# Turning softmax probabilities by VectorE blocks and SBUF-to-SBUF transfers in place of TensorE transposes

## The edit

Scores now take every fourth row of a graph as a chunk (`c::ROWCH`). VectorE transposes the probabilities in 32x32 blocks inside SBUF, in two instructions per step. Sixteen DMAs per step, issued by SP, move the blocks to their partitions in `probT`. The product with the values, and the residual, are done at s-4 in place of s-2, so `x2` has five buffers and `val` four. The order of steps alternates the second layer of graph g with the first layer of graph g+6. The scores' banks are free as soon as the exponentials are done. The copies to `probT` by ScalarE and VectorE are gone, the exponentials are interleaved with ScalarE's other work, and SP's loop is unrolled. The first stage isn't touched.

```diff
+        LAG = 6
+        order = [(0, g) for g in range(LAG)]
+        for g in range(GRAPHS):
+            order += [(L, i) for L, i in ((1, g), (0, g + LAG)) if i < GRAPHS]
...
+            def moved(t):
+
+                sp.wait_ge(S["tp"], 2 * t + 2)
+                reached(sp, "out", t - 2)
+                for f in range(4):
+                    for b in range(4):
+                        sp.dma_start(probT[f * 32:(f + 1) * 32, t % 2, :, b * 128:(b + 1) * 128],
+                                     turned_p[b * 32:(b + 1) * 32, t % 2, f::4, :]).then_inc(s_pr[t % 4], 16)
...
+            for s in range(T + DEPTH + 2):
+                if on(s - 2):
+                    moved(s - 2)
+                if turn_of(s - DEPTH - 1):
+                    store(graph_of(s - DEPTH - 1))
...
-                if on(base, Z):
-
-                    for half, s_norm in enumerate(("pna", "pnb")):
-                        reached(pe, s_norm, base, Z)
-                        for c in range(ROWCH):
-                            last = transpose(b_f[:, half * 512 + c * 128:half * 512 + (c + 1) * 128],
-                                             prob[:, Z % 2, c, half * 128:(half + 1) * 128], ident[:, :])
-                        last.then_inc(S["pt"], 1)
...
+                if on(V):
+                    reached(pe, "val", V)
+                    pe.wait_ge(s_pr[V % 4], READS * 16 * (V // 4 + 1))
+                    mm(b_u[0:N, :], val[:, V % 4, 0:N], probT[:, V % 2, 0, :], start=False, stop=False)
+                    mm(b_u[0:N, :], val[:, V % 4, N:2 * N], probT[:, V % 2, 1, :], start=False,
+                       stop=True).then_inc(S["out"], 1)
+                if on(Y):
+                    reached(pe, "key", Y)
+                    reached(pe, "exp", Y - 1)
                     for c in range(ROWCH):
-                        last = mm(b_f[:, c * NPOOL:(c + 1) * NPOOL], x2[0:N + 1, Y % 4, c * 128:(c + 1) * 128],
+                        last = mm(b_f[:, c * NPOOL:(c + 1) * NPOOL],
+                                  x2[0:N + 1, Y % XB, c::ROWCH],
                                   key[:, Y % 2, :], start=True, stop=True)
                     last.then_inc(S["f"], 1)
...
+                def turned_blocks(half, s_norm):
+
+                    reached(dve, s_norm, Z)
+                    V.transpose(turned_p[:, Z % 2, 4 * half:4 * half + 4, :].rearrange("p f (x c) -> p f c x", c=ROWCH),
+                                prob[:, Z % 2, :, half * 128:(half + 1) * 128].rearrange("p c (f x) -> p f c x", f=4)).then_inc(S["tp"], 1)
...
+                if on(Z):
+                    reached(dve, "exp", Z)
+                    V.reciprocal(rinv[:, Z % 2, :], rsum[:, Z % 2, :]).then_inc(S["rinv"], 1)
+                if on(X):
+                    reached(dve, "x2p", X)
+                    reached(dve, "out", X - XB)
+                    TT(x2[0:N, X % XB, :], b_c[0:N, :], w[layer(X)]["b2"][:, :], ALU.add).then_inc(S["x2"], 1)
+                if on(Z):
+                    reached(dve, "rinv", Z)
                     TT(prob[:, Z % 2, :, 128:256], prob[:, Z % 2, :, 128:256],
                        rinv[:, Z % 2, :].unsqueeze(2).to_broadcast([128, ROWCH, 128]), ALU.mult).then_inc(S["pnb"], 1)
...
+                    if Z >= 2:
+                        dve.wait_ge(s_pr[(Z - 2) % 4], READS * 16 * ((Z - 2) // 4 + 1))
+                    turned_blocks(1, "pnb")
+                    turned_blocks(0, "pna")
+                if on(O):
...
+                    reached(dve, "out", O)
+                    STT(xs[:, slot(O), :], b_u[0:N, :], w[layer(O)]["ushift"][:, :], xs[:, slot(O), :],
+                        ALU.add, ALU.add).then_inc(S["x"], 1)
+                if on(Y):
+                    reached(dve, "f", Y)
+                    reached(dve, "exp", Y - 2)
                     reduce(nmax[:, Y % 2, :], b_f[:, :].rearrange("p (k m) -> p k m", m=NPOOL), AX.X, ALU.max,
                            negate=True).then_inc(S["nmax"], 1)
```

More of the change, by code:

```diff
@@ L171, in build @@
                           wo=sb(f"wo_{L}", N, HID), col=sb(f"col_{L}", N, 8)))
-        SLOTS = 8
+        SLOTS, XB = 8, 5
         hw, hwo = sb("hw", N, SLOTS, HID), sb("hwo", N, 4, HID)
@@ L176, in build @@
         xs = sb("xs", N, SLOTS, DIN)
-        h, aggT, h1, x2 = sb("h", N, 2, DIN), sb("aggT", 128, 2, NC * N), sb("h1", HID, 2, N), sb("x2", 128, 4, DIN)
+        h, aggT, h1, x2 = sb("h", N, 2, DIN), sb("aggT", 128, 2, NC * N), sb("h1", HID, 2, N), sb("x2", 128, XB, DIN)
         phi, gp = sb("phi", HID, 2, NPOOL), sb("gp", HID, 2, NPOOL)
-        key, val = sb("key", N + 1, 2, NPOOL), sb("val", 128, 2, 2 * N)
+        turned_p = sb("turned_p", 128, 2, 8, DIN // 4)
+        key, val = sb("key", N + 1, 2, NPOOL), sb("val", 128, 4, 2 * N)
         prob, probT = sb("prob", 128, 2, ROWCH, NPOOL), sb("probT", 128, 2, 2, DIN)
@@ L196, in build @@
             pnegm pssq prstd ph phT phTs phw phws
-            stats lnr h agg aggT hw1p hw1 h1p h1 x2p x2 phip phi gpp gp keyp key valp val f nmax exp rinv pna pnb pt pta ptb out x"""
+            stats lnr h agg aggT hw1p hw1 h1p h1 x2p x2 phip phi gpp gp keyp key valp val f nmax exp rinv pna pnb tp out x"""
         S = {n: sem(n) for n in names.split()}
@@ L202, in build @@
         s_hwo = [sem(f"hwo{i}") for i in range(4)]
+        s_pr = [sem(f"pr{i}") for i in range(4)]
         hw_dram = nc.dram_tensor("hw_dram", (GRAPHS, N, HID), F32, kind="Internal").ap()
@@ L254, in bank, with graph_of, on, turn_of @@
             return 0 if graph < BESIDE and graph % 2 == 0 else 512
+        LAG = 6
+        order = [(0, g) for g in range(LAG)]
+        for g in range(GRAPHS):
+            order += [(L, i) for L, i in ((1, g), (0, g + LAG)) if i < GRAPHS]
+        first_step = {g: t for t, (L, g) in enumerate(order) if L == 0}
+        seconds = list(itertools.accumulate(L for L, _ in order))
+        DEPTH, READS = 4, 16
         def layer(t):
-            return (t % 8) // 4
+            return order[t][0]
+        def graph_of(t):
+            return order[t][1]
         def slot(t):
-            return ((t % 16) // 8) * 4 + t % 4
+            return order[t][1] % SLOTS
         def second(t):
[L264 to L278, removed]
+            return seconds[t] - 1
+        def on(t):
+            return 0 <= t < T
+        def turn_of(t):
+            return on(t) and layer(t) == 1
+        def reached(eng, s, t):
+            if t >= 0:
+                eng.wait_ge(S[s], t + 1)
         @block.sync
@@ new lines, in store, with reload, reload_hw @@
+            def store(g):
+                sp.wait_ge(S["x"], order.index((1, g)) + 1)
+                sp.dma_start(out[g], xs[:, g % SLOTS, :]).then_inc(s_out[g % SLOTS], 16)
+            def reload(g):
+                sp.wait_ge(s_out[g % SLOTS], 16 * (g // SLOTS) + 16)
+                sp.dma_start(xs[:, g % SLOTS, :], ins["x"][g + SLOTS]).then_inc(s_in[g % SLOTS], 16)
+            def reload_hw(g):
+                reached(sp, "h1p", first_step[g])
+                sp.dma_start(hw[:, g % SLOTS, :], hw_dram[g + SLOTS]).then_inc(s_hw[g % SLOTS], 16)
@@ L340, in _ @@
+            for s in range(T + DEPTH + 2):
[3 more added lines that the diff above has]
+                    store(graph_of(s - DEPTH - 1))
+                if on(s - 1) and layer(s - 1) == 0 and graph_of(s - 1) + SLOTS < GRAPHS:
+                    reload_hw(graph_of(s - 1))
+                if turn_of(s - DEPTH - 2) and graph_of(s - DEPTH - 2) + SLOTS < GRAPHS:
+                    reload(graph_of(s - DEPTH - 2))
             for b in range(SLOTS):
-                store(EIGHTS - 1, b)
@@ L342, in _ @@
-            for b in range(SLOTS):
-                sp.wait_ge(s_out[b], 16 * EIGHTS)
+                sp.wait_ge(s_out[b], 16 * (GRAPHS // SLOTS))
         @block.tensor
@@ L517, in _, with step @@
             pe.wait_ge(S["phws"], GRAPHS)
[L519 to L525, removed]
+            def step(s):
+                X, Y, Z, V = s, s - 1, s - 2, s - DEPTH
+                if turn_of(X):
+                    reached(pe, "h", second(X))
+                    reached(pe, "phi", Y - 1)
@@ L526, in step @@
                     for c in range(NC):
-                        last = transpose(b_a[:, c * N:(c + 1) * N], h[:, X % 2, c * 128:(c + 1) * 128], ident[0:N, 0:N])
+                        last = transpose(b_a[:, c * N:(c + 1) * N], h[:, second(X) % 2, c * 128:(c + 1) * 128], ident[0:N, 0:N])
                     last.then_inc(S["agg"], 1)
[L529 to L533, removed]
+                elif on(X):
+                    pe.wait_ge(s_hw[slot(X)], 16 * (graph_of(X) // SLOTS) + 16)
+                    reached(pe, "key", Y - 1)
+                    mm(b_h[0:HID, 0:N], hw[:, slot(X), :], U[:, :], start=True, stop=True).then_inc(S["h1p"], 1)
@@ L534, in step @@
+                if on(Y):
+                    reached(pe, "x2", Y)
+                    reached(pe, "gp", Y - 1)
```

(234 more changed lines are left out.)

## What the kernel has to compute

```python
agg = jnp.einsum('vn,bvd->bnd', U, features)
h = jax.nn.relu(agg @ W1 + b1)
x = h @ W2 + b2
g_x = _maxpool2(_pw_conv(x, g_w, g_b)).transpose(0, 2, 1)      # 256 x 128 a graph
theta_x = _pw_conv(x, th_w, th_b).transpose(0, 2, 1)           # 512 x 128
phi_x = _maxpool2(_pw_conv(x, ph_w, ph_b))                     # 128 x 256
f = jnp.einsum('blc,bcm->blm', theta_x, phi_x)                 # 512 x 256
f_div_C = jax.nn.softmax(f, axis=-1)
y = jnp.einsum('blm,bmc->blc', f_div_C, g_x).transpose(0, 2, 1)
...                                                            # wo, batch norm: w_y
z = w_y + x
return jnp.einsum('nv,bvd->bnd', U, z) + z
...
x = x + layer(relu(layernorm(x)))                              # twice, L0 and L1
```

## The kernel as it stood

| | |
|---|---|
| median of 3 runs | 3664.23 us (3663.91 to 3667.8) |
| profiled execution, its time and its span | 3666.82 us, 3665.0 us |
| TensorE matmul busy | 3249.0 us (89%) |
| VectorE busy | 2525.0 us (69%) |
| ScalarE busy | 1552.9 us (42%) |
| GpSimd busy | 790.9 us (22%) |
| 16 DMA engines, main queue | 11.3% |
| from 1200 to 3660 us: TensorE, VectorE, ScalarE, GpSimd | 2456.51, 1509.40, 1095.52, 487.45 us |
| TensorE clock granted, up to 1200 us and after | 0.76 and 1.00 of full speed |

### Its profile

One profiled execution on the slowest core, in us unless ns is written; L12 is line 12 of the kernel. 1 busy time (PEld: TensorE's weight loads), 2 busy tenths in 40 slices (PEclk: granted clock), 3 DMA queues, 4 the chain that ended last, 5 costly groups with the idle time before them and its releaser, 6 DMA issues.

```text
span 3665.0 us, 54709 instructions
## 1 busy us (share of the span) xinstructions
PE 3249.0 (89%) x14446; PEld 2121.7 (58%) x14446; DVE 2525.0 (69%) x10221; ACT 1552.9 (42%) x4659; POOL 790.9 (22%) x2145
## 2 busy tenths in 40 slices
PE   5777956766544999999999999999999999999999
PEld 4666833433332666666666666666666666666665
DVE  6887699999996666666666666666666666666665
ACT  4777611111141444444444444444444444444444
POOL 1222123333331122111212111211121221122111
PEclk9999667667655999999999999999999999999999
DMA  3222200000010010111101111011110111101010
GB/s 102 84 85 85 75 12 1 1 1 1 5 43 17 22 28 22 31 37 31 28 22 31 31 37 28 22 28 31 34 34 22 29 28 32 40 22 28 22 34 17
DMA packets 93598, 117.32 MB, mean 32 GB/s; under 512 B 13887, under 2 KB 46723, under 8 KB 93299
## 3 DMA queue, kind: packets, MB, share of 16 engines
q1 hardware_dynamic: 93299, 113.89, 11.3%
HBM read 74.53 MB, written 39.32 MB: 31 GB/s over the span
## 4 chain that ended last, share of the span: by engine, by line
PE 72%; DVE 21%; ACT 4%; issue 3%; SPq 0%; DVEq 0%; DMA 0%; POOL 0%; ACTq 0%; POOLq 0%
PE ps_f L597 12%; PE ps_f L576 6%; PE ps_c L582 6%; PE ps_e L533 6%; PE ps_a L554 6%; PE ps_u L604 6%; PE ps_u L606 6%; PE ps_u L563 6%; PE ps_h L569 4%; PE ps_h L540 3%; PE ps_w L588 3%; PE ps_a L527 1%; DVE sb_hist L1262 1%; DVE sb_w_b L1253 1%; PE ps_f L362 1%
## 5 line engine op out<-in xcount | busy, mean ns | idle before, releaser
L916 POOL TENSOR_TENSOR sb_prob<-sb_prob,sb_rinv 128x512 f32<-128x512 f32 x256 | 331.1, 1293 | 2012.6 <-DVE sb_rinv L1518 2012.6
L767 ACT ACTIVATE sb_prob<-ps_f,sb_nmax 128x256 f32<-128x256 f32 x1024 | 474.3, 474 | 581.6 <-DVE sb_nmax L1542 581.6
L1542 DVE TENSOR_REDUCE sb_nmax<-ps_f 128x4 f32<-128x1024 f32 x256 | 313.6, 1225 | 380.2 <-PE ps_f L597 380.2
L597 PE MATMUL ps_f<-sb_key,sb_x 121*128 121x256 f32 x2048 | 486.3, 380 | 0.4 <-DVE sb_probT L1532 0.4
L597 PEld LDWEIGHTS ps_f<-sb_key,sb_x 121*128 121x128 f32 x2048 | 370.0, 191 | 39.8 <-issue 0.6
L1532 DVE COPY sb_probT<-ps_f 128x512 f32<-128x512 f32 x256 | 177.1, 692 | 189.1 <-PE ps_f L576 188.9
L1549 DVE SCALAR_TENSOR_TENSOR sb_xs<-ps_u,sb_ushift,sb_xs 120x512 f32<-120x512 f32 x256 | 192.3, 751 | 137.3 <-PE ps_u L606 137.3
L576 PE MATMUL ps_f<-sb_tab_ident,sb_prob 128*128 128x128 f32 x2048 | 265.3, 273 | 1.4 <-POOL sb_prob L916 1.4
L533 PE MATMUL ps_e<-sb_x,sb_gT 121*128 121x512 f32 x512 | 264.1, 597 | 0.8 <-DVE sb_x L1537 0.8
L554 PE MATMUL ps_a<-sb_x,sb_pT 121*128 121x512 f32 x512 | 264.0, 597 | 0.0
L582 PE MATMUL ps_c<-sb_W,sb_h 128*120 128x512 f32 x512 | 263.4, 596 | 0.5 <-ACT sb_h L781 0.5
(11 more groups left out here) (479 smaller groups left out, 6222.4 us busy)
## 6 DMA issues: line engine op xcount, KB each, us to landing
sb_xs<-in_x_dram SPq DMA_DIRECT2D x256, 240.0 KB, 3.0
out_dram<-sb_xs SPq DMA_DIRECT2D x128, 240.0 KB, 2.5
hw_dram<-sb_hwo SPq DMA_DIRECT2D x128, 60.0 KB, 1.6
sb_hw<-hw_dram SPq DMA_DIRECT2D x128, 60.0 KB, 2.2
sb_W<-in_L_gnn_W_dram SPq DMA_DIRECT2D x4, 256.0 KB
sb_b<-in_L_gnn_b_dram SPq DMA_DIRECT2D x2, 240.0 KB
sb_tab_own<-tab_own_dram SPq DMA_DIRECT2D x1, 225.0 KB
sb_tab_notown<-tab_notown_dram SPq DMA_DIRECT2D x1, 225.0 KB
```

The lines of the kernel that those rows point to most:

```text
L597: last = mm(b_f[:, c * NPOOL:(c + 1) * NPOOL], x2[0:N + 1, Y % 4, c * 128:(c + 1) * 128], key[:, Y % 2, :], start=True, stop=True)
L767: last = A(prob[:, Z % 2, c, :], b_f[:, c * NPOOL:(c + 1) * NPOOL], ACT.Exp, bias=nmax[:, Z % 2, c:c + 1], accum_out=rsum[:, Z % 2, c:c + 1])
L916: P.tensor_tensor(prob[:, Z % 2, :, 0:128], prob[:, Z % 2, :, 0:128], rinv[:, Z % 2, :].unsqueeze(2).to_broadcast([128, ROWCH, 128]), ALU. ...
L1542: reduce(nmax[:, Y % 2, :], b_f[:, :].rearrange("p (k m) -> p k m", m=NPOOL), AX.X, ALU.max, negate=True).then_inc(S["nmax"], 1)
```

## Measured

Change in run time: +12.3%.

The kernel with the change takes 4119.98 us (median of 4 runs, 4113.53 to 4121.95), beside 3666.02 us for the kernel before in the same rounds: a ratio of 1.1232, interval 1.1212 to 1.1252. It is 12% slower. The profiled execution's span is 4111.7 us.

The account below looks back on a forecast made before the run. The prediction took TensorE to bound the second two thirds of the span: 3664 us less 223 us for the transposes gives 3441 us, plus 15 us for stalls and drain makes 3456 us, range 3425 to 3630.

Parts of the forecast that it names:

- The failed step: SP queue: 17.5 DMA issues a step at 0.38 us, about 6.7 us, which fits beside 8.82 us.
- a step of 8.82 us: Step time after eight transposes, 0.87 us, leave TensorE's chain; the step before took 9.69 us.
- The way to the other side: SP queue: transfers at 0.6 us an issue make a step 10.5 us, time about 3870 us; chance of slower 0.21.
- The gain on TensorE: Eight transposes a step leave TensorE's chain: 0.87 us each step, 223 us over 256 steps.
- The VectorE term: VectorE loses a copy and gains two block transposes, put at 0.734 us, its pass over the same 128x512.
- the chain of maximum, exponentials and transposes: Loop from row maximum through exponentials and five VectorE passes: 7.6 us, some 8.2 with reciprocal and handovers, against 8.82.

## Afterwards

### Why the prediction was wrong

- **The failed step is the price of an issue.** The prediction took 0.34 to 0.41 us for a DMA issue from stores and loads of whole tiles in the first stage, put 17.5 issues a step at 0.38 us, 6.7 us in all, and let them fit beside a step of 8.82 us. An issue of these transfers takes 0.60 us, with 0.04 us to the next: sixteen need 10.2 us before any load or store. The queue of SP, which issues them, was full, and the step was 11.40 us in place of 9.69. That is the main cause of the 454 us by which the kernel became slower: with eight of the sixteen transfers and all other work as it was, it took 3438.78 us.
- **It is the number of issues, not the bytes.** With the same 512 KB per step in four transfers over all partitions, the kernel took 3435.38 us; an issue there took 0.621 us for four times the bytes. With pieces of 1 KB in place of 512 B it took 4070.01 us, an issue 0.591 us. With the source of the transfers in HBM in place of SBUF it took 4092.45 us, and with that source in one stretch 4086.15 us, an issue 0.594 us in both. Why these issues take 0.60 us, and plain loads 0.41, stays open.
- **The way to the other side was named, at the right size.** The prediction said that 0.6 us an issue would make the step 10.5 us and the time about 3870 us. The price was right; what this sum left out is the 0.04 us from one issue to the next. Sixteen times 0.64 us and one and a half loads or stores make about 11.1 us, and much of the rest to 11.40 is single issues that took longer, up to 2.0 us. TensorE also ran slower at times: after one wait of 3.8 us for the transfers its granted clock was 0.50 (the lower level, 1.2 GHz) from 2624 to 2626 us, and the eight score matmuls behind it took 2.87 us in place of 1.85. As SP's queue had hardly a pause from 1700 to 3900 us, no run shows that this adds to the time. The prediction gave this side a chance of 0.21; nothing in the trace of the kernel before had a transfer of this kind, so the price was open.
- **The gain on TensorE was right, and its close agreement is partly luck.** The eight transposes of a step were to give back 0.87 us. Freed of the queue, the step is 8.77 us with TensorE without a gap, beside the 8.82 forecast. Two terms that the prediction did not have nearly cancel there. The scores' weights, now every fourth column, load in 0.32 us (0.19 before), and the eight score matmuls take 1.85 us in place of 1.74, 0.11 us more a step. The keys' product of a first-layer step took 0.67 us of the chain before, as its weights waited for VectorE's max pooling, and takes 0.43 us in the freed run, where no such wait is left: some 0.12 us less a step in the mean of both layers. The two runs so freed, at 3435 and 3439 us, leave out part of the turning, so they suggest what the change could bring and are not versions of it.
- **The VectorE term was low and cost nothing.** A block transpose takes 1.09 to 1.11 us, not the 0.734 us of the pass it was likened to. With half of the transfers the chain of maximum, exponentials and transposes still ended in time, and TensorE never waited for it.

The Trainium skill, page "Perfetto Trace Analysis", section "What 'DMA-bound' means", lists among the bounds the sequencer that issues the DMAs, told by a track that is solid with DMA slices. The trace agrees: sixteen issues fill 10.18 us with 0.04 us between them while the DMA engines are at 22.9%. The same section of the Trainium skill says that for this bound large descriptors are what matter; here pieces of twice the size moved an issue from 597 to 591 ns, and a quarter of the issues removed the bound, so the measurement decides for fewer transfers. The Trainium skill, page "DMA: Bandwidth & Descriptors", section "Issuing engines are not separate DMA queues", calls the time to initiate a DMA usually small relative to the DMA itself; here it is 0.64 us beside 1.9 us to landing, paid one after the other, while landings overlap.

### What to carry to other kernels

Count the DMA issues that one step adds to a queue and price each by an issue of the same shape; the bytes and the share of the DMA engines say nothing of this bound. If the trace has no such issue, take the price as open: here 0.38 us fitted and 0.64 us did not, and sixteen issues a step magnify the gap. A layout that does the same move in fewer issues, even with more bytes in each, is what to look for before the engine work is moved. No run here has such a layout with all of the move in it, and none shares the issues between two engines' queues, so what either would give isn't shown.

### What was not expected of the hardware

- The issue of a transfer hardly depends on its size: 597 ns for 32 KB over 32 partitions, 621 ns for 128 KB over 128; plain loads of 60 and 240 KB back to back take 409 and 410 ns.
- A load or store issued right behind such a transfer takes 0.58 us, where it took 0.32 to 0.35 us on a quiet queue.
- VectorE's float32 transpose in 32x32 blocks of 128x512, with the written elements four apart, takes 1.09 to 1.11 us, 1.6 times a multiplication over the same elements (0.68 us).
- The weight load of a 121x128 float32 tile takes 0.32 us when its columns lie four elements apart, and 0.19 us when they lie together.
